# End of the gather stage of a graph transformer layer: perceptron lag, weight loads, last tiles' norm

### What does this kernel compute?

```python
xn  = layernorm(x)
agg = segment_sum(edge_weight[:, None] * xn[src], dst, N)
gnn = relu(((1 + eps) * xn + agg) @ gnn_w1 + gnn_b1) @ gnn_w2 + gnn_b2     # graph perceptron
x   = x + gnn + mix(xn)                                                    # mix: linear attention and its perceptron
xn2 = layernorm(x)
probs = softmax(xn2 @ gate_w + gate_b)                                     # router over 8 experts
out = x + sum over the two likeliest experts e of probs[:, e] * (gelu(xn2 @ W1[e] + b1[e]) @ W2[e] + b2[e])
```

### What does the change do?

`READY`, the number of groups by which the graph perceptron stands behind the first group of its tile, becomes 6 instead of 8, in TensorE's, VectorE's and ScalarE's programs alike and in the flag's test. The store of tile 21 (`TAIL[0] - 1`) moves behind two of the weight loads, and the third load waits for all groups. For the three tiles of the tail VectorE takes the reciprocal of the deviation and normalises (`settle`), where ScalarE negated the deviation, formed a shift and normalised. VectorE loads the flag before it keeps the last logits. In the branch that is taken only if the flag is set, VectorE takes square roots by 64 unrolled iterations, so that ScalarE's root of all 25 tiles ahead of the router goes.

```diff
-    READY = 2 * CH
+    READY = 6
+    SHORT = 2 * CH - READY
...
-        dve.tensor_tensor(ahead[:, :], order[:, 0:GROUPS], bank[6][0:1, 0:GROUPS], ALU.subtract)
+        dve.tensor_tensor(ahead[:, :], order[:, SHORT:SHORT + GROUPS], bank[6][0:1, 0:GROUPS], ALU.subtract)
...
-        if g >= READY and g % CH == 0:
-            pe_g1(pe, g // CH - 2)
-        if g > READY and g % CH == 1:
-            pe_g2(pe, g // CH - 2)
+        if g >= READY and (g - READY) % CH == 0:
+            pe_g1(pe, (g - READY) // CH)
+        if g > READY and (g - READY) % CH == 1:
+            pe_g2(pe, (g - READY) // CH)
...
+        if t == 5:
+            pe.wait_ge(S["kv_steps"], 3)
...
-            if g > READY and g % CH == 2:
-                add_g2(g // CH - 2)
+            if g > READY and (g - READY) % CH == 2:
+                add_g2((g - READY) // CH)
...
+        def settle(t):
+            dve.wait_ge(S["std_ready"], TAIL[0] + t + 1)
+            dve_link(dve, dve.reciprocal(inv2[:, t, 0:1], std2[:, t, 0:1]))
+            dve.wait_ge(S["n2_T"], t - 2)
+            dve.wait_ge(n2_stored[t % 3], 16 * (t // 3))
+            dve.tensor_scalar(xn2(t), row(t), mv[:, t, 0:1], inv2[:, t, 0:1], ALU.subtract, ALU.mult).then_inc(S["n2_ready"], 1)
...
-        for t in range(NT - 3, NT):
+        for t in range(NT - 2, NT):
             add_g2(t)
-            if t - 1 in TAIL:
-                invert(t - 1)
-        invert(NT - 1)
+            settle(t - 1)
+        settle(NT - 1)
+        taken, = load_values(mybir.EngineType.DVE, flag[0:1, 0:1], 1, "the outcome of a comparison")
         for t in TAIL:
             keep_logits(t)
...
             act.activation(std2[:, t, 0:1], mv[:, t, 1:2], ACT.Sqrt, bias=epsln[:, 0:1]).then_inc(S["std_ready"], 1)
+            if t in TAIL:
+                return
...
         for t in TAIL:
             if t not in full[STEPS2 - 1]:
                 roots(t)
-            normalise(t)
-            if t - 1 in TAIL:
-                keep_turned(t - 1)
+            if t > TAIL[1]:
+                keep_turned(t - 2)
+        keep_turned(NT - 2)
         keep_turned(NT - 1)
...
-    def dve_far(dve):
-        taken, = load_values(mybir.EngineType.DVE, flag[0:1, 0:1], 1, "the outcome of a comparison")
+    def dve_far(dve, taken):
         with dve.If(taken == 1):
...
+            for _ in range(ROOT_STEPS):
+                link(dve.reciprocal(rstd[:, :], std[:, :]))
+                link(dve.tensor_tensor(rstd[:, :], rstd[:, :], half_var[:, :], ALU.mult))
+                link(dve.scalar_tensor_tensor(out=std[:, :], in0=std[:, :], scalar=0.5, in1=rstd[:, :], op0=ALU.mult, op1=ALU.add))
...
-        for t in range(NT - 5, TAIL[0]):
+        for t in range(NT - 5, TAIL[0] - 1):
             store(t)
         load_w1(1, GROUPS - 6)
         load_w1(0, GROUPS - 4)
-        load_w1(2, GROUPS - 2)
+        store(TAIL[0] - 1)
+        load_w1(2, GROUPS)
         load_w1(3, GROUPS)
         for t in TAIL:
             store(t)
...
     def act_router(act):
-        act.wait_ge(S["stats_final"], 1)
-        act.activation(std[:, :], mv[:, :, 1], ACT.Sqrt, bias=epsln[:, 0:1]).then_inc(S["std_final"], 1)
```

More of the change, by code:

```diff
@@ L132, in graph_layer @@
     base = sb("base", [1, -(-GROUPS // 8) * 8], I32)
+    READY = 6
+    SHORT = 2 * CH - READY
     far = sb("far", [1, 4]); flag = sb("flag", [1, 1], I32); idx = sb("idx", [P, 1], I32)
-    order = sb("order", [1, -(-GROUPS // CH) * CH]); ahead = sb("ahead", [1, GROUPS]); sorted_ = sb("sorted", [P, 1]); shift2 = sb("shift2", [P, NT])
+    order = sb("order", [1, -(-(GROUPS + SHORT) // CH) * CH]); ahead = sb("ahead", [1, GROUPS]); sorted_ = sb("sorted", [P, 1]); shift2 = sb("shift2", [P, NT])
     onehot = spare[:, 0:HOTS * CH * WIN].rearrange("p (b j n) -> p b j n", b=HOTS, j=CH)
@@ L227, in pool_prologue @@
                   allow_small_or_imprecise_dtypes=True).then_inc(S["consts"], 1)
-        pool.iota(order[:, :].rearrange("p (a b) -> p a b", b=CH), pattern=[[P, -(-GROUPS // CH)], [0, CH]], base=-P, channel_multiplier=0,
+        pool.iota(order[:, :].rearrange("p (a b) -> p a b", b=CH), pattern=[[P, -(-(GROUPS + SHORT) // CH)], [0, CH]], base=-P, channel_multiplier=0,
                   allow_small_or_imprecise_dtypes=True).then_inc(S["consts"], 1)
@@ L605, in add @@
             dve.wait_ge(S["win_ready"], g + 1)
-            if g >= READY and g % CH == 0:
-                dve.wait_ge(S["g1_ready"], g // CH - 1)
+            if g >= READY and (g - READY) % CH == 0:
+                dve.wait_ge(S["g1_ready"], (g - READY) // CH + 1)
             if g > 0:
@@ L745, in dve_graph @@
         dve.wait_ge(S["logit_kept"], NT)
+        return taken
     def act_graph(act):
@@ L756, in relu_after @@
                 act.wait_ge(S["rest_loaded"], REST)
-            if g >= READY and g % CH == 0:
-                relu(g // CH - 2)
+            if g >= READY and (g - READY) % CH == 0:
+                relu((g - READY) // CH)
         def roots(t):
@@ L824, in act_graph @@
                 roots(t)
-            normalise(t)
-            if t - 1 in TAIL:
-                keep_turned(t - 1)
+            if t > TAIL[1]:
+                keep_turned(t - 2)
+        keep_turned(NT - 2)
         keep_turned(NT - 1)
-    for n in ("far_left", "far_free", "far_idx", "far_got", "far_scaled", "far_onehot", "far_sums", "far_added", "again_vector", "again_tensor", "again_stored", "stats_final", "std_final"):
+    for n in ("far_left", "far_free", "far_idx", "far_got", "far_scaled", "far_onehot", "far_sums", "far_added", "again_vector", "again_tensor", "again_stored"):
         S[n] = sem(n)
@@ L838, in graph_layer @@
     again_T = halves(z2)
-    AGAIN = 4 * NT + 1
+    AGAIN, ROOT_STEPS = 4 * NT + 1, 64
+    AGAIN_B = AGAIN + 4 + 3 * ROOT_STEPS
+    half_var = shift2
     again_x, again_xT = spare[:, 0:D], spare[:, D:2 * D]
@@ L856, in pool_far @@
             with pool.Fori(0, NT) as t:
-                pool.wait_ge(S["again_vector"], t * 3 + (AGAIN + 2))
+                pool.wait_ge(S["again_vector"], t * 3 + (AGAIN_B + 1))
                 pool.sem_inc(S["pool_past"], 1)
@@ L907, in dve_far, with link @@
             after(AGAIN)
+            n = AGAIN
+            def link(ins):
+                nonlocal n
+                n += 1
+                ins.then_inc(S["again_vector"], 1)
+                dve.wait_ge(S["again_vector"], n)
             for t in range(NT):
                 ins = dve.bn_aggr(mv[:, t, :], stats[:, t, :])
[L910 to L913, removed]
+            link(ins)
+            link(dve.tensor_scalar(half_var[:, :], mv[:, :, 1], 0.5, LN_EPS / 2, ALU.mult, ALU.add))
+            link(dve.tensor_scalar(std[:, :], half_var[:, :], 0.5, None, ALU.add))
+            for _ in range(ROOT_STEPS):
+                link(dve.reciprocal(rstd[:, :], std[:, :]))
+                link(dve.tensor_tensor(rstd[:, :], rstd[:, :], half_var[:, :], ALU.mult))
+                link(dve.scalar_tensor_tensor(out=std[:, :], in0=std[:, :], scalar=0.5, in1=rstd[:, :], op0=ALU.mult, op1=ALU.add))
+            link(dve.reciprocal(rstd[:, :], std[:, :]))
+            assert n == AGAIN_B
             with dve.Fori(0, NT) as t:
@@ L921, in dve_far @@
                 dve.sem_inc(S["dve_past"], 1)
-            after(AGAIN + 1 + 3 * NT)
-        dve.sem_inc(S["stats_final"], 1)
+            after(AGAIN_B + 3 * NT)
         dve.sem_inc(S["agg_ready"], 1)
@@ L952, in pe_far @@
             with pe.Fori(0, NT) as t:
-                pe.wait_ge(S["again_vector"], t * 3 + (AGAIN + 2))
+                pe.wait_ge(S["again_vector"], t * 3 + (AGAIN_B + 1))
                 pe.sem_inc(S["pe_past"], 1)
@@ L957, in pe_far @@
                 ins.then_inc(S["again_tensor"], 1)
-                pe.wait_ge(S["again_vector"], t * 3 + (AGAIN + 3))
+                pe.wait_ge(S["again_vector"], t * 3 + (AGAIN_B + 2))
                 pe.sem_inc(S["pe_past"], 1)
@@ L1506, in _ @@
             dve_prologue(dve)
-            dve_graph(dve)
-            dve_far(dve)
+            taken = dve_graph(dve)
+            dve_far(dve, taken)
             dve_router(dve)
```

### Where does the old version spend its time?

How to read it: one execution, slowest core, us unless ns; L and a number is a source line. 1 busy time by engine, 2 the same in 40 slices (tenths; PEclk the granted TensorE clock), 3 DMA queues, 4 the chain that set the end, 5 groups by cost and what they waited for, 6 DMA issues and landing times.

```text
span 881.1 us, 16258 instructions
## 1 busy us (share of the span) xinstructions
PE 743.7 (84%) x5098; PEld 681.0 (77%) x5099; DVE 545.2 (62%) x1405; ACT 254.0 (29%) x696; POOL 528.8 (60%) x589
## 2 busy tenths in 40 slices
PE   2789999889999999999999997435999999999700
PEld 2579988778999999999999997334788888888600
DVE  6756566446567667667566642497666667666454
ACT  2711111012323333333323223611433333333200
POOL 1277777777777777777777777002466666666200
PEclk9699999879999999999999996555999999999855
DMA  7674444433333443353334367300122221222185
GB/s 238 188 227 136 126 126 124 111 102 107 110 114 109 114 118 114 112 164 112 114 108 116 106 209 231 135 0 22 56 65 71 68 69 65 71 70 67 42 259 177
DMA packets 62971, 103.07 MB, mean 117 GB/s; under 512 B 15177, under 2 KB 43806, under 8 KB 62787
## 3 DMA queue, kind: packets, MB, share of 16 engines
q0 software_dynamic: 24192, 66.09, 25.5%
q1 hardware_dynamic: 35153, 32.45, 11.8%
q10 hardware_dynamic: 3570, 3.80, 1.3%
HBM read 85.21 MB, written 17.09 MB: 116 GB/s over the span
## 4 chain that ended last, share of the span: by engine, by line
PE 46%; POOL 16%; DVE 15%; issue 12%; DMA 6%; DVEq 2%; ACT 2%; ACTq 1%; SPq 0%; POOLq 0%
POOL e_w L415 16%; PE bank L428 13%; PE bank L539 9%; PE bank L1245 6%; PE bank L528 5%; DVE aggT_parts L1377 3%; DVE aggT L1401 2%; PE bank L451 2%; PE bank L445 2%; PE bank L561 2%; DVE aggT L1391 2%; DMA spare<-expert_results 2%; DMA e_w<-xn_rows,c_src 1%; PE bank L572 1%; PE bank L1322 1%
## 5 line engine op out<-in xcount | busy, mean ns | idle before, releaser
L415 POOL DMA_INDIRECT e_w<-xn_rows,c_src x392 | 381.2, 973 | 152.4 <-issue 117.0
L428 PEld LDWEIGHTS bank<-spare,e_w 128*128 128x128 f32 x1568 | 193.2, 198 | 22.3 <-issue 13.8
L428 PE MATMUL bank<-spare,e_w 128*128 128x64 f32 x1568 | 193.6, 279 | 14.6 <-DMA e_w<-xn_rows,c_src 13.9
L611 DVE TENSOR_TENSOR aggT<-aggT,bank 128x128 f32 x98 | 27.8, 283 | 121.0 <-PE bank L428 76.5
L1245 PE MATMUL bank<-xT_parts,aggT_parts 128*128 x224 | 85.2, 390 | 10.2 <-DVE aggT_parts L1380 6.7
L1363 ACT ACTIVATE aggT<-bank,e_b 128x128 f32<-128x128 f32 x224 | 60.8, 384 | 101.3 <-PE bank L1328 101.2
L1290 POOL DMA_INDIRECT expert_results<-aggT,to_idx x56 | 59.3, 1059 | 50.3 <-DVE aggT L1391 41.7
L1275 POOL DMA_INDIRECT aggT<-xn_rows,from_idx x56 | 64.6, 1153 | 32.2 <-POOL from_idx L1271 23.7
L1245 PE MATMUL bank<-mix_w_parts,aggT_parts 128*128 x224 | 74.7, 344 | 0.0
L1380 DVE TENSOR_TENSOR aggT_parts<-aggT,aggT_parts 128x256 fp32r<-128x256 f32 (+1 forms) x112 | 55.1, 492 | 16.5
L539 PE MATMUL bank<-xT,mix_w 128*128 128x128 f32 x400 | 61.7, 277 | 0.0
(11 more groups left out here) (227 smaller groups left out, 1387.9 us busy)
## 6 DMA issues: line engine op xcount, KB each, us to landing
e_w<-xn_rows,c_src POOLq DMA_INDIRECT x392, 2.8
aggT<-expert_results SPq DMA_DIRECT2D x12, 512.0 KB, 5.8
q_w<-in_L_ffn_W SPq DMA_DIRECT2D x4, 1024.0 KB, 6.7
e_w<-in_L_ffn_W SPq DMA_DIRECT2D x4, 1024.0 KB, 7.9
xn_rows<-e_w SPq DMA_DIRECT2D x5, 640.0 KB, 3.3
q_w<-xn_rows SPq DMA_DIRECT2D x25, 128.0 KB, 2.3
xn_rows<-q_w SPq DMA_DIRECT2D x25, 128.0 KB
out<-aggT ACTq DMA_DIRECT2D x6, 512.0 KB, 4.8
```

Of the source, the lines that this page charges most:

```text
L415: pool.indirect_dma_start(out=ring[c % RING], out_offset=None, in_=xn_rows[:, :], in_offset=bass.IndirectOffsetOnAxis(ap=c_src[:, c:c + 1] ...
L428: ins = pe.matmul(win(g)[:, m * WIN:(m + 1) * WIN], ring[s][:, m * P:(m + 1) * P], onehot[:, g % HOTS, j, :], start=(j == 0 and m == 0), s ...
```

### How long did it take before?

| | |
|---|---|
| median of 3 runs | 878.15 us (877.59 to 880.88) |
| the profiled execution | 882.69 us |
| its span | 881.1 us |
| PE busy | 743.7 us (84%) |
| DVE busy | 545.2 us (62%) |
| POOL busy | 528.8 us (60%) |
| first and last gather issued | 37.7 and 537.1 us |
| router begins (L1110) | 564.56 us |

### Did it help?

New time over old: 0.9854, so faster.

The changed kernel takes 865.59 us, the median of 4 runs (864.07 to 869.55), against 878.1 us (877.59 to 880.88): a ratio of 0.9854, with a 95% interval of 0.9832 to 0.9875. The profiled executions stand further apart, 866.08 and 882.69 us (spans 864.5 and 881.1): that of before was 4.6 us above its median.

A forecast was written before the change was run, and what follows sets the result against it. GpSimd's gather issue was taken to bound the stage up to 537 us, then the chain from last gather to router. Savings of 3.7, 2.1, 1.7 and 0.6 us sum to 8.1: 878.15 to 870.0 us, range 867.0 to 874.3.

The forecast's parts named there:

- All ahead of a router that starts when its inputs are there: At the router: all 8.1 us of savings lie ahead of it and shorten the kernel from 878.15 to 870.0 us.
- The late gather: Last gather, issued at 537.07: with two weight loads earlier and the third held back, it takes 2.8 us, 3.7 less.
- The slower way that was feared: Early loads each hold gathers back 3.7 us, late loads delay the router's weight splitting some 5: about 882 us; slower 0.03.
- The product of tile 22 behind the last group: Between last group and tile 23's first product: it moves ahead of the group, leaving VectorE's addition, some 0.4 us; 2.1 less.
- The tail and the flag: From tile 23's addition to the router: 1.7 us less by VectorE's normalisation, 0.6 by the flag's load moved earlier.

### Why the prediction went the right way and came out too small

The change took 12.5 us off (878.1 to 865.59 us) where 8.1 were forecast. The main cause of the difference is a term that the forecast did not have: about 5 us come from the experts' loop, some 150 instructions behind the added code, because that code moved the loop in VectorE's program. The other 7.6 us, by subtraction, are the chain ahead of the router; in the profiled executions it is 7.9 us shorter from the last gather's issue to the router (27.5 to 19.6 us). That this comes so close to the forecast 8.1 is luck: a stall of 2.9 us and a gain of 2.8 us from TensorE's clock, neither of them forecast, cancel.

**"All ahead of a router that starts when its inputs are there", with nothing behind it: this step failed.** The loop's 24 iterations went from 7.65 to 7.44 us with the same instructions, the whole loop, from first to last scatter, from 206.1 to 201.4 us. With only 12 dead instructions added to the kernel before, in a branch that is never taken, the iteration went to 7.44 us and the kernel to 0.9944 of its time, 4.9 us less. With 54 dead instructions added to the changed kernel it went back to 7.65 us, and the kernel from 0.9854 to 0.9904 of the time before, 4.4 us more. That is the cause shown from both sides.

In VectorE's program the loop begins at instruction 1471 in the kernel before and at 1723 in the one with 54 dead instructions, and at 1483, 1489, 1663 or 1669 in the six other kernels measured; the whole loop took 206.1 and 206.5 us in those two and 200.8 to 201.5 us in the six. A slow iteration holds two pauses of 0.1 us on VectorE's sequencer that a quick one lacks: one lies behind the jump back in both slow kernels; the other lies behind the second instruction of the loop in the first and behind the fifth in the second, at 1473 and 1728, 255 apart (256 apart, at 1500 and 1756, in the compiled programs, where the kernels with added dead instructions have one branch more). A reading that fits all eight is a boundary that comes back about every 256 instructions, with 0.1 us for each crossing, forward and by the jump back. One every 128 would fit them too.

The Trainium skill's page Runtime: NRT & Kernel Launch, section Instruction fetch mechanics, says that an engine's instruction memory is refilled in 16 KiB blocks of 256 instructions; the two places, 255 apart by count, agree. It calls the cost of a crossing mostly hidden; in this loop, whose chain runs through VectorE's sequencer, it is 0.2 us of 7.65.

**The late gather, 3.7 us less: right.** The last gather was to arrive 2.8 us after its issue once two of the weight loads went ahead of a store. It arrived after 3.23 us instead of 6.53, 3.3 us less; in two more executions of the changed kernel, with other dead code, after 2.82 and 4.26 us. The row that was read as three loads at 534.56 us holds the second, third and fourth; three do go out within 1.1 us, at 534.06, 534.56 and 535.15, so that the conclusion holds, by luck. With the old order of stores and loads put back it took 6.39 us again, and the kernel 0.9900 instead of 0.9854 of the time before, by intervals that overlap a little. The slower way that was feared did not come: the last gather was issued no later, and no wait for a weight load stands in the chain from there to 597 us.

**The product of tile 22 behind the last group, 2.1 us less: right as read from that place, too small as the price of the lag.** The gap between the last group and the products behind it went from 2.49 to 0.47 us. With the perceptron put back to eight groups behind its tile and all else kept, the kernel lost not 2.0 but 6.8 us (0.9932): with the gather no longer late, TensorE worked off two groups and both products of that tile in one row, at half clock. In the changed kernel those products run at 529 to 534.5 us, where the granted clock is 1.00. Without the new order of loads the kernel lost 4.0 us and without the shorter lag 6.8, together more than the 7.6 us that the whole chain gained: the parts do not add up.

**The tail and the flag, 1.7 and 0.6 us less: the first was right, the second had the wrong sign.** The first was for the norm of the last three tiles, now on VectorE, the second for loading the flag ahead of the logits. From the addition of tile 23 to the end of the last logits 8.37 us (555.37 to 563.74) became 5.69 (544.96 to 550.65), 2.7 less; in the execution with 54 dead instructions, where TensorE's clock was as low as before, it was 6.93 us, 1.4 less. But then VectorE idled for 3.71 us instead of 0.82, 2.9 more. The branch that follows the flag's load had grown by 193 instructions, of which none runs. The diff showed them and I passed over them as code that is never reached. With 4 unrolled iterations instead of 64 the idle time was 0.73 us, so that loading the flag earlier saved 0.1 us at most, and the kernel stood at 0.9814; with as long a dead branch in the kernel before, the idle time was 6.03 us. Among the eight kernels VectorE's jump goes over 110 to 123 instructions in the three with 0.73 to 0.83 us and over 302 to 357 in the five with 3.71 to 6.03 us. Whether the length itself counts is not shown, since no jump between those lengths was tried. With boundaries every 256 instructions, at 1244 and 1500 of the compiled programs, the three short jumps (from 1236 or 1242 to 1350, 1363 and 1369) pass one and the five long ones (to 1543, 1549 or 1604) pass two.

The Trainium skill, in the same section, says that a taken jump whose target is not in the two blocks at hand waits for a fetch; the two classes agree with that. It gives no time for it, and why the stall varies from 3.71 to 6.03 us was not tried.

**TensorE's clock, which the sum did not have.** In 537 to 548 us the granted clock was 0.50 in the kernel before, the lower of its two levels (1.2 GHz) throughout, and 0.84 in the changed one; the last group took 1.98 us instead of 3.65, and from the first products to the addition of tile 23 it was 4.41 us instead of 5.50. That is 2.8 us of the profiled execution, and about what the stall cost. It is not a steady gain: in the changed kernel with 54 dead instructions, which does the same work up to there with a gather that came in 2.82 us, the clock was 0.53 and the group took 3.66 us, and in the changed kernel with 4 unrolled iterations it was 0.69 and 3.36 us. TensorE had idled for 2.78 us ahead of that group in the kernel before, 1.25 in the changed one, 1.82 in the third and 2.33 in the fourth. In the seven executions other than the changed kernel's the group took 3.36 to 3.66 us; what sets the clock within that was not tried.

The range, 867.0 to 874.3 us, would have held the changed kernel with its loop in the slow place (0.9904 of 878.1 is 869.7 us).

### What carries over to other kernels?

When a change adds or removes instructions, also dead ones, compare a loop that it does not touch: if an iteration differs by a constant amount with equal instructions, and the pauses are put down to issue on a sequencer that is on the chain, try a few dead instructions ahead of the loop before crediting the change. A branch that is never taken can cost time by the code that is jumped over (3 to 5 us here for some 190 instructions more); keep a long slow path out of the straight line of the engine that sets the pace. At the end of a stage read which transfer was issued just ahead of the last gather, and price the parts of such a change together: taken out one at a time, the shorter lag cost 6.8 us where its own row showed 2.0.

### What did the runs show of the hardware?

- A loop of 35 VectorE instructions took 7.65 us or 7.44 us an iteration, each steady to 0.02 us over some 20 iterations, by its place in the program alone.
- VectorE idled for 3.71 to 6.03 us around a jump over 302 instructions or more, and for 0.73 to 0.83 us around the same jump over 110 to 123.
- With three loads of 1024 KB issued 1.9 to 3.0 us ahead of it, a gather of 128 rows took 6.53 us to land; the median is 2.8.
- The same instructions ran at a granted clock of 0.84, 0.69 or 0.53 in 537 to 548 us, in three executions of programs that differ only in dead code.
